# The last 64 hidden columns of each expert in one 128-wide block

**Trace summary.** The page is one execution under the profiler, slowest core; times in us unless marked ns, Lnnn a source line. Parts: engine busy times, 40 slices in busy tenths (PEclk is TensorE's granted clock), DMA queues, the critical chain, the costliest instruction groups (busy, mean ns, idle before and its releaser), DMA issues.

```text
span 2262.1 us, 52418 instructions
## 1 busy us (share of the span) xinstructions
PE 1827.0 (81%) x20028; PEld 1357.1 (60%) x20028; DVE 1470.0 (65%) x2810; ACT 1100.3 (49%) x2670; POOL 746.7 (33%) x849
## 2 busy tenths in 40 slices
PE   2777787777777777877777777658689999999998
PEld 1454555555555555555555555436578888888887
DVE  1687778878877787778788777747453333333347
ACT  1556555655566555556555655523353333333332
POOL 2343333333424332433334343207212323232320
PEclk8888888889889888889898898859899999999999
DMA  2100010000001000100010000012231111111133
GB/s 83 65 17 17 17 32 17 17 21 27 17 17 32 17 17 16 32 17 17 17 32 17 17 23 13 4 48 88 87 109 34 48 39 46 41 43 44 43 149 123
DMA packets 61455, 87.89 MB, mean 39 GB/s; under 512 B 7328, under 2 KB 49520, under 8 KB 61216
## 3 DMA queue, kind: packets, MB, share of 16 engines
q1 hardware_dynamic: 41232, 36.29, 5.3%
q0 software_dynamic: 10688, 33.11, 4.1%
q10 hardware_dynamic: 9296, 15.14, 2.1%
HBM read 66.16 MB, written 18.35 MB: 37 GB/s over the span
## 4 chain that ended last, share of the span: by engine, by line
PE 57%; DVE 23%; issue 9%; ACT 6%; POOL 3%; SPq 1%; DMA 1%; ACTq 0%; DVEq 0%; POOLq 0%
PE ps L1022 16%; PE ps L708 12%; PE ps L1035 9%; PE ps L716 8%; PE ps L703 7%; DVE experts L1430 3%; POOL experts L653 3%; DVE experts L1440 2%; DVE work L1412 2%; ACT experts L1152 2%; DVE experts L1456 2%; PE ps L785 1%; PE ps L846 1%; ACT work L1112 1%; DVE experts L1490 1%
## 5 line engine op out<-in xcount | busy, mean ns | idle before, releaser
L1022 PE MATMUL ps<-work,experts 128*128 128x256 f16 x3888 | 443.9, 276 | 17.6 <-ACT work L1317 8.9
L1022 PEld LDWEIGHTS ps<-work,experts 128*128 (+1 forms) x3888 | 380.8, 99 | 68.5 <-issue 10.4
L703 PE MATMUL ps<-cst,experts 128*128 128x128 f32 x1376 | 238.9, 313 | 124.9 <-DVE experts L1490 56.8
L1112 ACT ACTIVATE experts<-ps 128x512 f16<-128x512 f32 (+3 forms) x416 | 253.7, 647 | 81.0 <-PE ps L703 74.3
L703 PEld LDWEIGHTS ps<-cst,experts 128*128 128x128 f32 x1376 | 177.3, 160 | 176.0 <-issue 111.1
L708 PE MATMUL ps<-experts 128*128 128x512 f32 (+1 forms) x640 | 281.5, 580 | 1.4 <-ACT experts L1112 1.4
L1112 ACT ACTIVATE work<-work 128x768 f16<-128x768 f32 x108 | 90.9, 842 | 364.3 <-PE ps L1035 225.5
L1171 ACT ACTIVATE experts<-ps,experts 128x256 f32<-128x256 f32 x512 | 235.7, 476 | 64.4 <-DVE experts L1430 64.4
L1035 PE MATMUL ps<-experts,work 128*128 (+3 forms) x1944 | 237.8, 273 | 2.9 <-DVE work L1705 2.9
L582 POOL TENSOR_TENSOR experts<-experts,cst 128x128 f32<-128x128 f32 x256 | 135.1, 564 | 288.7 <-DVE experts L1440 288.7
L1697 DVE SCALAR_TENSOR_TENSOR work<-ps,work 128x768 f32<-128x768 f32 x108 | 103.4, 957 | 166.5 <-PE ps L1022 164.8
(11 more groups left out here) (187 smaller groups left out, 3042.1 us busy)
## 6 DMA issues: line engine op xcount, KB each, us to landing
experts<-in_ctx SPq DMA_DIRECT2D x32, 512.0 KB, 4.6
experts<-choice_out POOLq DMA_DIRECT2D x8, 1024.0 KB, 13.2
experts<-in_x SPq DMA_DIRECT2D x32, 128.0 KB, 2.2
token_in<-experts SPq DMA_DIRECT2D x32, 128.0 KB, 1.7
work<-token_in SPq DMA_DIRECT2D x32, 128.0 KB, 2.3
work<-in_L_ffn_routed_gate ACTq DMA_DIRECT2D x8, 352.0 KB, 3.1
work<-in_L_ffn_routed_up ACTq DMA_DIRECT2D x8, 352.0 KB, 4.0
out<-x_all POOLq DMA_DIRECT2D x5, 512.0 KB, 3.3
```

The source lines that it names most:

```text
L703: ins = pe.transpose(bank[:, k * P:(k + 1) * P], a, ident)
L1022: ins = pe.matmul(ps[:, 1 + 3 * part + c // 2, (c % 2) * R:(c % 2 + 1) * R], experts_h[:, e, at:at + P], e_rows_t[k][:, b * DK + kk, :], s ...
L1112: nc.scalar.activation(dst, src, ACT.Copy).then_inc(done, 1)
```

**Timings so far.**

| what | value |
|---|---|
| median of 3 runs | 2262.29 us (2258.83 to 2265.43) |
| span of the profiled execution | 2262.1 us |
| busy share: PE, PEld, DVE, ACT, POOL | 81%, 60%, 65%, 49%, 33% |
| gate and up matmuls (L1022) | 3888, of 256 columns |
| down matmuls (L1035) | 1944, of 256 columns |
| share of the chain that ended last: L1022, L1035 | 16%, 9% |
| 1700 to 2000 us: PE, DVE, ACT busy | 300.0, 107.3, 101.0 us; granted clock 1.00 |
| 2180 to 2262 us: PE, DVE, ACT busy | 75.1, 52.6, 23.3 us; granted clock 1.00 |
| gate and up matmuls up to 1700, 1700 to 2000, 2000 to 2180, after 2180 us | 756, 1717, 1021, 396 |
| VectorE, 512 columns out of PSUM (L1824, mean) | 0.692 us |
| VectorE, x_all sums of 256 columns (L1889, in the chain) | 1.68 us for four |

**Computes.**

```python
def _expert(x, wg, wu, wd):
    return jax.nn.silu(x @ wg) * (x @ wu) @ wd
shared_out = _expert(x, shared_gate, shared_up, shared_down)
...
scores, idx = jax.lax.top_k(probs, TOPK)          # TOPK = 2 of 7
...
for e in range(n_exp):
    combined = combined + _expert(xf, routed_gate[e], routed_up[e], routed_down[e]) * weights[:, e:e + 1]
return shared_out + combined.reshape(b, s, d)
```

**Change tried.** The up columns are stored with their last 64 first. The 128 columns that start at gate column 640 are then the last 64 of gate and the last 64 of up, and one group of six matmuls makes both, where two groups stood: partitions 0 to 63 of the block are gate, 64 to 127 are up. Only three blocks of gate and two of up remain in the second half. VectorE multiplies the last block in an operation of its own, whose inputs lie at partitions 64 and 0, and makes its low part in another, which writes partitions 64 to 127 of the tile of high parts. The last 64 rows of the down weights are loaded twice, at partitions 0 and 64, so that one matmul over 128 rows gives (high + low) by high, and a second one over 64 rows high by low, in the place of three. The loads change accordingly: three transfers instead of two for a gate and up chunk, and one more for the last rows of down. The clearing of unused weight rows is dropped, and one clearing of `e_hid` is added.

```diff
--- before.py
+++ after.py
@@ -522,13 +522,12 @@
     @block.gpsimd
     def _(pool):
 
-        nc.gpsimd.memset(experts[:, 1, EW - D:], 0.0).then_inc(S["fill_ready"], 1)
         pool.wait_ge(S["consts_loaded"], 16)
         for k in range(2):
             ins = nc.gpsimd.tensor_tensor(ident_2[:, k * SQ:(k + 1) * SQ], ident[:, 0:SQ], ident[:, SQ:P], ALU.add)
         ins.then_inc(S["fill_ready"], 1)
         nc.gpsimd.tensor_copy(ident_h1, ident).then_inc(S["fill_ready"], 1)
-        pool.wait_ge(S["fill_ready"], 3)
+        pool.wait_ge(S["fill_ready"], 2)
 
         def load_shared():
 
@@ -537,9 +536,11 @@
             down = w[:, EW_UP:].rearrange("p (c n) -> p c n", c=HT)
             main = (HT - 1) * P
             pool.dma_start(up[:, :, 0, :], sgate.rearrange("(k p) n -> p k n", p=P)).then_inc(s, 16)
-            pool.dma_start(up[:, :, 1, :], sup.rearrange("(k p) n -> p k n", p=P)).then_inc(s, 16)
+            pool.dma_start(up[:, :, 1, 0:HR], sup.rearrange("(k p) n -> p k n", p=P)[:, :, main:]).then_inc(s, 16)
+            pool.dma_start(up[:, :, 1, HR:], sup.rearrange("(k p) n -> p k n", p=P)[:, :, 0:main]).then_inc(s, 16)
             pool.dma_start(down[:, 0:HT - 1, :], sdown[0:main, :].rearrange("(c p) n -> p c n", p=P)).then_inc(s, 16)
-            pool.dma_start(down[0:HR, HT - 1, :], sdown[main:, :]).then_inc(s, 16)
+            for at in (0, HR):
+                pool.dma_start(down[at:at + HR, HT - 1, :], sdown[main:, :]).then_inc(s, 16)
 
         def split_x2(g):
 
@@ -975,7 +976,7 @@
 
         pe.wait_ge(S["consts_loaded"], 16)
         pe.wait_ge(S["weights_loaded"], 16 * WEIGHT_DMAS)
-        pe.wait_ge(S["fill_ready"], 3)
+        pe.wait_ge(S["fill_ready"], 2)
         zero = Step(0, 0)
         turn_ctx(zero)
         for t in range(4):
@@ -1009,32 +1010,45 @@
                                        rows[:, (a * 2 * DK + m) * P:(a * 2 * DK + m + 1) * P], ident_h)
             ins.then_inc(S["rows_turned"], 1)
 
+        def columns(out, t, k, e, at):
+
+            for kk in range(DK):
+                for a, b in ((0, 0), (0, 1), (1, 0)):
+                    lo = a * EW + 2 * kk * HID + at
+                    ins = pe.matmul(out, experts_h[:, e, lo:lo + P], e_rows_t[k][:, b * DK + kk, :],
+                                    start=(kk == 0 and a + b == 0), stop=(kk == DK - 1 and a == 1))
+            return ins
+
         def up(t, k, e, half):
 
             wait(pe, S["rows_t_ready"], t + 1)
-            for part, (free, done) in enumerate((("silu_ready", "gate_done"), ("hid_ready", "up_done"))):
-                wait(pe, S[free], t * 2 + half)
-                for c in range(half * HT // 2, (half + 1) * HT // 2):
-                    for kk in range(DK):
-                        for a, b in ((0, 0), (0, 1), (1, 0)):
-
-                            at = a * EW + (2 * kk + part) * HID + c * P
-                            ins = pe.matmul(ps[:, 1 + 3 * part + c // 2, (c % 2) * R:(c % 2 + 1) * R],
-                                            experts_h[:, e, at:at + P], e_rows_t[k][:, b * DK + kk, :],
-                                            start=(kk == 0 and a + b == 0), stop=(kk == DK - 1 and a == 1))
-                ins.then_inc(S[done], 1)
+            blocks_of = range(half * HT // 2, (half + 1) * HT // 2)
+            wait(pe, S["silu_ready"], t * 2 + half)
+
+            for c in blocks_of:
+                ins = columns(ps[:, 1 + c // 2, (c % 2) * R:(c % 2 + 1) * R], t, k, e, c * P)
+            ins.then_inc(S["gate_done"], 1)
+            wait(pe, S["hid_ready"], t * 2 + half)
+            for c in blocks_of:
+                if c < HT - 1:
+                    ins = columns(ps[:, 4 + c // 2, (c % 2) * R:(c % 2 + 1) * R], t, k, e, HID + HR + c * P)
+            ins.then_inc(S["up_done"], 1)
 
         def down(t, e):
             wait(pe, S["hid_lo_ready"], t * 2 + 2)
             wait(pe, S["y_ready"], t)
             for r in range(2):
-                for c in range(HT):
-                    n = P if c < HT - 1 else HR
+                out, rows = ps[:, 7, r * D:(r + 1) * D], slice(r * P, (r + 1) * P)
+                for c in range(HT - 1):
                     for a, b in ((0, 0), (0, 1), (1, 0)):
                         at = b * EW + EW_UP + c * D
-                        ins = pe.matmul(ps[:, 7, r * D:(r + 1) * D], e_hid_s[a][0:n, c, r * P:(r + 1) * P],
-                                        experts_h[0:n, e, at:at + D],
-                                        start=(c == 0 and a + b == 0), stop=(c == HT - 1 and a == 1))
+                        pe.matmul(out, e_hid_s[a][:, c, rows], experts_h[:, e, at:at + D],
+                                  start=(c == 0 and a + b == 0), stop=False)
+
+                at = EW_UP + (HT - 1) * D
+                pe.matmul(out, e_hid_s[0][:, HT - 1, rows], experts_h[:, e, at:at + D], start=False, stop=False)
+                ins = pe.matmul(out, e_hid_s[0][0:HR, HT - 1, rows], experts_h[0:HR, e, EW + at:EW + at + D],
+                                start=False, stop=True)
             ins.then_inc(S["down_done"], 1)
 
         pe.wait_ge(S["shared_lo"], 1)
@@ -1295,7 +1309,7 @@
         def third(p):
             step(p)
 
-            act.wait_ge(S["shared_loaded"], 64)
+            act.wait_ge(S["shared_loaded"], 96)
             nc.scalar.activation(experts_h[:, 0, 0:EW], experts[:, 1, :], ACT.Copy, scale=W_SCALE)\
                 .then_inc(S["shared_hi"], 1)
 
@@ -1333,7 +1347,8 @@
             raw, done = w_raw[CHUNK_PLACE[n]], chunk_loaded[CHUNK_SEM[n]]
             if c < DK:
                 act.dma_start(raw[:, 0:HID], rgate[e, c * P:(c + 1) * P, :]).then_inc(done, 16)
-                act.dma_start(raw[:, HID:2 * HID], rup[e, c * P:(c + 1) * P, :]).then_inc(done, 16)
+                act.dma_start(raw[:, HID:HID + HR], rup[e, c * P:(c + 1) * P, HID - HR:]).then_inc(done, 16)
+                act.dma_start(raw[:, HID + HR:2 * HID], rup[e, c * P:(c + 1) * P, 0:HID - HR]).then_inc(done, 16)
             else:
                 k = HT // 2
                 lo, hi = (c - DK) * k * P, min((c - DK + 1) * k * P, HID)
@@ -1341,13 +1356,15 @@
                 act.dma_start(raw[:, 0:full * D].rearrange("p (c n) -> p c n", n=D),
                               rdown[e, lo:lo + full * P, :].rearrange("(c p) n -> p c n", p=P)).then_inc(done, 16)
                 if full < k:
-                    act.dma_start(raw[0:HR, full * D:k * D], rdown[e, lo + full * P:hi, :]).then_inc(done, 16)
+                    for at in (0, HR):
+                        act.dma_start(raw[at:at + HR, full * D:k * D], rdown[e, lo + full * P:hi, :])\
+                            .then_inc(done, 16)
 
         def chunk_high(n):
 
             e, c = n // NCHUNK, n % NCHUNK
 
-            loads = sum(1 if m % NCHUNK == DK else 2 for m in range(n + 1) if CHUNK_SEM[m] == CHUNK_SEM[n])
+            loads = sum(1 if m % NCHUNK == DK else 3 for m in range(n + 1) if CHUNK_SEM[m] == CHUNK_SEM[n])
             act.wait_ge(chunk_loaded[CHUNK_SEM[n]], 16 * loads)
             if n % NCHUNK == 0 and e > 0:
 
@@ -1694,15 +1711,26 @@
             wait(dve, S["silu_ready"], t * 2 + half + 1)
 
             wait(dve, S["hid_lo_ready"], t * 2 + half)
-            v.scalar_tensor_tensor(out=e_hid, in0=ps_flat[:, 2048 + half * HALF:2048 + (half + 1) * HALF],
-                                   scalar=1 / W_SCALE, in1=e_silu, op0=ALU.mult, op1=ALU.mult)\
-                .then_inc(S["hid_ready"], 1)
+            n = HALF - half * R
+            ins = v.scalar_tensor_tensor(out=e_hid[:, 0:n], in0=ps_flat[:, 2048 + half * HALF:2048 + half * HALF + n],
+                                         scalar=1 / W_SCALE, in1=e_silu[:, 0:n], op0=ALU.mult, op1=ALU.mult)
+            if half:
+
+                ins = v.scalar_tensor_tensor(out=e_hid[0:HR, n:], in0=ps[HR:P, 3, R:2 * R], scalar=1 / W_SCALE,
+                                             in1=e_silu[0:HR, n:], op0=ALU.mult, op1=ALU.mult)
+            ins.then_inc(S["hid_ready"], 1)
 
         def hidden_low(t, half):
             wait(dve, S["hid_hi_ready"], t * 2 + half + 1)
-            c = slice(half * HT // 2, (half + 1) * HT // 2)
+            n = HALF - half * R
+            c = slice(half * HT // 2, (half + 1) * HT // 2 - half)
             high, low = (h[:, c, :].rearrange("p c n -> p (c n)") for h in e_hid_s)
-            v.tensor_tensor(low, e_hid, high, ALU.subtract).then_inc(S["hid_lo_ready"], 1)
+            ins = v.tensor_tensor(low, e_hid[:, 0:n], high, ALU.subtract)
+            if half:
+
+                tail = e_hid_s[0][:, HT - 1, :]
+                ins = v.tensor_tensor(tail[HR:P], e_hid[0:HR, n:], tail[0:HR], ALU.subtract)
+            ins.then_inc(S["hid_lo_ready"], 1)
 
 
         count = [0]
@@ -1717,9 +1745,7 @@
         dve.wait_ge(S["logits_ready"], NPAIR)
         dve.wait_ge(x2n_stored[0], 16 * NPAIR // 2)
         dve.wait_ge(x2n_stored[1], 16 * NPAIR // 2)
-        for raw in w_raw[0:5]:
```

(3 more changed lines are left out.)

**Estimate beforehand.** The prediction took TensorE to bound the 54 feed-forward tiles for most of the time. Its terms summed as 2262.3 - 35.7 - 2.5 + 1.5 = 2225.6 us; it predicted 2225.5 us, range 2217 to 2238.

**Outcome.** Change in run time: -1.0%.

| | median us | range us |
|---|---|---|
| before | 2263.29 | 2258.83 to 2265.43 |
| changed | 2242.34 | 2234.34 to 2244.36 |

The ratio is 0.9899 with a 95% interval of 0.9879 to 0.9918: about 21 to 23 us are gained, where 37 to 38 us were forecast. The profiled execution of the changed kernel has a span of 2232.5 us; it was the fastest of its four runs.

What follows compares the result with a forecast made beforehand.

Steps and rivals of the forecast that it cites:

- about 1.5 us in all: Tiles 7 to 9 (weight conversion) and 51 to 53 (VectorE's sums): longer pairs and extra transfers cost about 1.5 us.
- The 2.5 us that tiles 4 to 6 were to save: Tiles 4 to 6, ahead of those that wait for weight conversion: the change saves about 2.5 us.
- The price of a matmul: Dense tiles: 116 TensorE instructions in 12.65 us, 0.109 us each; eight fewer matmuls save 0.87 us a tile.
- the 35.7 forecast: Dense tiles 10 to 50: 41 tiles at 0.87 us each save 35.7 us.
- The check that the silu and VectorE's pairs fit: Second half of a tile: hidden-value chain some 3.4 us beside 3.93 of matmuls; silu 0.81 beside 1.31; no wait opens.
- The first tiles: Tiles 0 to 3 save nothing, since the end of the routing waits 58.3 us for GpSimd.
- The last tiles: Tiles 51 to 53 wait for VectorE's sums of the results; longer pairs cost there, within the 1.5 us.
- The strongest way to the other side: Dense tiles: cross-partition operations at 1.2 us, not 0.42, lose 0.3 net a tile; about 2276 us; slower given 0.03.

Runs made afterwards that it cites:

- second trace: The changed kernel run once more with no edit, for its median and another trace: 2241.1 us, ratio 0.9902.

**Why the forecast had the sign right and the size wrong.**

**The main cause.** The kernel gained 21 us and not 37 because the change gives ScalarE more transfers to issue, in the one stretch in which ScalarE's stream is on the path. The up weights of a chunk come in two transfers instead of one and the last 64 down rows are loaded twice: 21 more transfers in ScalarE's stream. In tiles 4 to 9 ScalarE spent 19.9 us on issuing 43 transfers, against 12.4 us on 30 before, and its conversions of weights waited 32.4 us, against 24.5. These tiles, in which the routed weights are loaded and converted, took 93.2 and 95.1 us in two traces, against 84.3. With the extra transfers put alone into the kernel before, it went from 2263.7 to 2272.1 us. With the same transfers issued by SyncE, the changed kernel went from about 2241.5 to 2230.3 us, and these tiles took 86.9 us.

**The step that failed.** The forecast named the extra transfers and the longer VectorE pairs together and put them at "about 1.5 us in all". It read these tiles as bound by the conversion of weights, which they are, but did not ask which engine issues the loads: it is ScalarE, whose stream also carries those conversions. An issue of 0.45 us is not in its busy time, and so the profile's table of busy shares does not show it; the timeline before the change did, 0.33 to 0.50 us for each. The chain of waits before the change, taken with its shortest pieces, runs through these issues too, of 0.34 and 0.46 us, between VectorE's part of one conversion and ScalarE's part of the next. The term was mis-sized: tiles 4 to 9 got 8.9 and 10.8 us longer in two traces and the end 1.1 us longer, where the forecast had 1.5 us for both. The 2.5 us that tiles 4 to 6 were to save did not come either; they got 1.7 and 3.7 us longer.

**Where those microseconds lie.** Of the 8.9 us of the first trace, 3.9 are the clock. The 36 gate and up matmuls of a first half took 6.3 and 5.8 us in tiles 8 and 9 instead of 4.1, since TensorE came back from waits of 4.75 and 2.90 us (2.75 and 1.06 before) at the lower of its two levels. In the second trace tile 5 ran so too, and the clock took 5.4 of the 10.8 us. The other 5.0 and 5.5 us are longer waits. The issues grew by 19.9 - 12.4 = 7.5 us: eight of 0.45 us for up, five of 0.61 for down, and two of down that took 1.00 and 0.88 us instead of 0.50. Part of them fell into time in which ScalarE waited anyway, and the removed matmuls pay a little back; how much each does was not measured. VectorE's pairs, put alone into the kernel before, added no wait in this stretch. TensorE waited 2.75 us ahead of tile 8 as before, and the 1.7 us by which the stretch still grew were the clock, 0.63 in place of 1.00 behind that same wait. So the clock's share differs from one execution to another, and what decides it is not shown. The Trainium skill ("TensorE: Matmul & The Clock Gate", part 1) says that an idle TensorE falls back to 1.2 GHz; the trace agrees, with 0.50 of full clock after the gap of 4.75 us.

**What was right.** The price of a matmul, 0.109 us from the distance between neighbours, held: 0.87 us a tile, and the 41 tiles from 10 to 50 got shorter by 34.7 us of the 35.7 forecast. The check that the silu and VectorE's pairs fit beside TensorE's work held as well. The first tiles saved nothing, as said, since the wait for GpSimd stayed (58.0 us).

**Small terms.** The last tiles were forecast as bound by VectorE. They are, and grew by 1.1 us from tile 51 on: a round of sums went from 13.05 to 13.64 us, of which the pairs alone, put into the kernel before, made 0.13. In the sum over the second trace: 0.4 for the start, 10.8 for tiles 4 to 9, -34.9 for the dense tiles, 1.2 for the end make -22.5 us, with spans of 2239.7 and 2262.1 us.

**The strongest way to the other side** was that operations across partitions would be slow. They took 0.42 us, as those in place. The rival that mattered was not listed.

**What stays open.** Up to tile 4 the changed kernel took 1601.8 us in one trace and 1607.2 in another, and 1601.1 to 1612.1 in its variants. That stretch is mostly attention, with a mean granted clock of 0.85 before 1595 us; its scatter was not explained. It makes 5.4 of the 7.2 us by which the two traced executions of the changed kernel differ. That it also makes the rest of the scatter of single runs, 2234 to 2244 us, is likely and not shown. And the fastest version, with all loads on SyncE and three sums of a late tile moved into VectorE's gaps (2221.5 us), still waits 5.7 us for the last down rows of the routed weights; no run here removes that wait.

**What to carry to other kernels.**

Ask of every transfer that a change adds which engine issues it and what else is in that engine's stream: here 0.45 us of issue on the engine that also converts the weights cost more than the packets, and moving the issue to SyncE, which issues only its own loads of rows in that stretch, gave back 11 us for the extra ones and 17 for all (there with one transfer for both copies of the last down rows). When a wait changes its releaser in a list of waits, compare the sum over all releasers: here one entry went from 0.8 to 24.1 us, and the waiting itself from 24.5 to 32.4. A saving on the bound engine counts only in the stages in which it is bound: count those tiles, and look in the others for what the change adds to the engine that binds there. Where the bound engine's wait gets longer, price the lower clock behind it too, here 1.7 to 2.2 us for each time it fell in tiles 5 to 9 of the changed kernel.

**What the hardware showed that was not expected.**

Two transfers of 64 rows mostly cost ScalarE 0.50 and 0.61 us in a row, and one transfer that writes both copies cost 0.53 us: the price is by the transfer and hardly by its rows. A transfer of 128 rows of 64 columns cost 0.45 us to issue, as much as one of 640 columns. An operation of VectorE over 64 partitions and 256 columns took 0.42 us, which is what the 128-partition ones of 256 columns took (1.68 us for four). Behind a wait of TensorE of 2.75 us, the same in two kernels, the granted clock was 1.00 in one and 0.63 in the other.
